# Second attention: scores from groups of 32 rows, two items in one go, and no masked copies of the queries

**Profiler page.** The page is one execution under the profiler, slowest core; times in us unless marked ns, Lnnn a source line. Parts: engine busy times, 40 slices in busy tenths (PEclk is TensorE's granted clock), DMA queues, the critical chain, the costliest instruction groups (busy, mean ns, idle before and its releaser), DMA issues. The chain is left out here.

```text
span 1733.1 us, 28163 instructions
## 1 busy us (share of the span) xinstructions
PE 1537.1 (89%) x9624; PEld 1287.0 (74%) x9624; DVE 1065.6 (61%) x2135; ACT 865.8 (50%) x2808; POOL 691.5 (40%) x696
## 2 busy tenths in 40 slices
PE   5888777899898976877999789999999999999976
PEld 4666666778787865766777577888888888888855
DVE  6787856576868686466666545464645455554554
ACT  5666622576767673025454245364545545363531
POOL 2211040634444424044444266373736455564520
PEclk9999968999999996967999989999999999999996
DMA  3000011000000001014323011010101010101001
GB/s 132 13 14 7 1 43 31 25 19 2 26 1 7 2 1 43 1 49 116 109 73 109 2 61 37 25 36 24 38 23 61 0 61 9 52 12 48 1 13 49
DMA packets 18002, 59.60 MB, mean 34 GB/s; under 512 B 3072, under 2 KB 3328, under 8 KB 15616
## 3 DMA queue, kind: packets, MB, share of 16 engines
q1 hardware_dynamic: 17920, 58.52, 10.5%
HBM read 56.41 MB, written 2.10 MB: 34 GB/s over the span
## 5 line engine op out<-in xcount | busy, mean ns | idle before, releaser
L727 ACT ACTIVATE a_prob<-bank,a_minus_max 128x128 f32<-128x128 f32 x768 | 221.0, 380 | 64.2 <-DVE a_minus_max L839 62.9
L839 DVE TENSOR_REDUCE a_minus_max<-bank 128x4 f32<-128x512 f32 x192 | 130.5, 680 | 70.1 <-PE bank L49 70.1
L1784 ACT ACTIVATE a_prob<-a_prob,a_minus_max 128x128 f32<-128x128 f32 x256 | 99.8, 391 | 128.1 <-DVE a_minus_max L1854 128.1
L49 PE MATMUL bank<-a_wo_hi,a_oT_hi 128*128 128x512 f32 x320 | 135.8, 424 | 14.4 <-DVE a_oT_lo L1860 6.6
L855 DVE TENSOR_TENSOR a_pT_lo<-bank,a_pT_hi 128x512 f16<-128x512 f32 x192 | 131.3, 684 | 26.2 <-ACT a_pT_hi L723 25.6
L723 ACT CAST a_pT_hi<-bank 128x512 f16<-128x512 f32 x192 | 114.3, 595 | 42.5 <-PE bank L620 41.9
L49 PE MATMUL bank<-a_wo_hi,a_oT_lo 128*128 128x512 f32 x320 | 127.6, 399 | 0.0
L49 PE MATMUL bank<-a_wo_lo,a_oT_hi 128*128 128x512 f32 x320 | 127.4, 398 | 0.0
L620 PE MATMUL bank<-consts_sb,a_prob 128*128 128x128 f32 x768 | 116.5, 275 | 0.0
L620 PEld LDWEIGHTS bank<-consts_sb,a_prob 128*128 128x128 f32 x768 | 97.0, 142 | 26.3 <-issue 0.8
L1860 DVE TENSOR_TENSOR a_oT_lo<-bank,a_oT_hi 128x512 fp32r<-128x512 f32 x64 | 44.2, 691 | 105.3 <-ACT a_oT_hi L1790 105.3
(11 more groups left out here) (287 smaller groups left out, 4963.3 us busy)
## 6 DMA issues: line engine op xcount, KB each, us to landing
f_packed<-in_L_packed SPq DMA_DIRECT2D x11, 768.0 KB, 4.9
a_raw<-in_L_wq SPq DMA_DIRECT2D x8, 1024.0 KB, 4.9
a_raw<-in_L_wo SPq DMA_DIRECT2D x8, 1024.0 KB, 4.7
f_scales<-in_L_s SPq DMA_DIRECT2D x22, 256.0 KB, 5.6
a_raw<-in_L_wkv SPq DMA_DIRECT2D x8, 512.0 KB, 3.3
a_w_nat<-in_L_wqkv SPq DMA_DIRECT2D x4, 768.0 KB, 5.4
f_scales<-in_L_s SPq DMA_DIRECT2D x44, 64.0 KB, 4.7
x<-in_x SPq DMA_DIRECT2D x2, 1024.0 KB, 6.6
```

Of the source, the lines that this page charges most:

```text
L49: ins = nc.tensor.matmul(out, stationary[s], moving[m], start=first and n == 0, stop=last and n == 2)
L727: ins = nc.scalar.activation(prob[:, n % 4, h * P:(h + 1) * P], S[n % 2][:, h * P:(h + 1) * P], ACT.Exp, bias=minus_max[:, n % 4, h:h + 1])
L839: nc.vector.tensor_reduce(minus_max[:, n % 4, :], scores, AX.X, ALU.max, negate=True).then_inc(max_ready, 1)
L1784: ins = nc.scalar.activation(prob[:, n % 3, h, :], prob[:, n % 3, h, :], ACT.Exp, bias=minus_max[:, n % 3, h:h + 1], accum_out=sums[:, n % ...
```

**Timings so far.**

| | us |
|---|---|
| median of the timed runs | 1719.79 (1717.01 to 1729.82) |
| the profiled execution's own time (span) | 1733.1 |
| TensorE matmul busy in 400 to 480 us | 72.94 of 80 |
| VectorE busy in 400 to 480 us | 61.59 of 80 |
| ScalarE busy in 400 to 480 us | 57.35 of 80 |
| GpSimd busy in 400 to 480 us | 33.86 of 80 |
| granted TensorE clock in 400 to 480 us | 1.00 |

**Computes.**

```python
def _L1_xattn_ref(q, k, v, Wq, bq, Wk, bk, Wv, bv, interference, amp, Wo, bo):
    # 8 batches of 128 tokens, dm = 512 = H * dk * M, H = 16, dk = 8, M = 4
    def proj(x, W, bias):
        y = (x @ W.T + bias).reshape(b, s, H, dk, M)
        return jnp.transpose(y, (0, 2, 1, 3, 4))
    qh, kh, vh = proj(q, Wq, bq), proj(k, Wk, bk), proj(v, Wv, bv)
    def interfere(x):
        return x + 0.1 * amp[0] * jnp.einsum('bhsdi,hij->bhsdj', x, interference)
    qh, kh, vh = (interfere(qh), interfere(kh), interfere(vh))
    scores = jnp.einsum('bhqdm,bhkdm->bhqkm', qh, kh) / math.sqrt(dk)
    weights = jax.nn.softmax(scores, axis=3)
    out = jnp.einsum('bhqkm,bhkdm->bhqdm', weights, vh)
    out = jnp.transpose(out, (0, 2, 1, 3, 4)).reshape(b, s, dm)
    return out @ Wo.T + bo
```

**Modification.** The queries of the second attention are kept in one unmasked copy, written by ScalarE (high) and VectorE (low) straight from the projection's bank. The masked copies of the queries, on GpSimd and, ahead of the first pass, on ScalarE and VectorE, are gone; those of the keys stay. The scores take only the 32 rows of the item's head from both operands. They are issued for two items at even ticks, pass by pass: pass 0 of item n, pass 0 of item n+1, pass 1 of item n, and so on. Both banks S are written then, so the wait ahead of them is for the exponentials of item n-1. The order of everything else on TensorE, ScalarE and VectorE is as before.

```diff
-        qT = pair("qT", [P, 4 if own_kv else 1, TOK])
+        qT = pair("qT", [P, 1, TOK])
...
-                    masked_copies(g, turn, "q1", g * N + 1)
...
-                        masked_copies(g + 1, turn, "q0", g * N + N // 2)
...
-                            if own_kv:
-                                pe.wait_ge(masked, g * 4 + (2 * half + 4))
-                            elif half == 0:
+                            if own_kv:
+                                pe.wait_ge(masked, g * 2 + (half + 2))
+                            if half == 0:
                                 pe.wait_ge(m_free, before.tile("q0") + 3)
                             else:
                                 pe.wait_ge(m_free, turn.tile("q1") + 3)
-                        pe.wait_ge(p_ready, g * N + (n + 1))
                         tok = slice(b * P, (b + 1) * P)
-                        keys_of = slice(0, 4) if own_kv else slice(4 * s, 4 * s + 4)
-                        split_passes(nc, S[n % 2][:, :].rearrange("p (a t) -> p a t", a=4),
-                                     [x[:, s if own_kv else 0, tok] for x in qT], [x[:, keys_of, tok] for x in kTm],
-                                     True, True).then_inc(s_full, 1)
+                        if own_kv and n % 2 == 0:
+
+                            pe.wait_ge(p_ready, g * N + (n + 2))
+                            for i, (x, y) in enumerate(PASSES):
+                                for u in range(2):
+                                    rows = slice(32 * (s + u), 32 * (s + u + 1))
+                                    ins = nc.tensor.matmul(S[u][:, :].rearrange("p (a t) -> p a t", a=4), qT[x][rows, 0, tok],
+                                                           kTm[y][rows, :, tok], start=i == 0, stop=i == 2)
+                                    if i == 2:
+                                        ins.then_inc(s_full, 1)
...
-                    act.wait_ge(masked, turn.masks(name) + 1)
-                    col = "qk".index(name[0])
-                    nc.scalar.activation(temp[0][:, col, :], bank[:, :], ACT.Identity, bias=bias[:, col:col + 1]).then_inc(m_high, 1)
+                    cols = slice(int(name[1]) * HALF, (int(name[1]) + 1) * HALF)
+                    nc.scalar.activation(qT[0][:, 0, cols], bank[:, :], ACT.Identity, bias=bias[:, 0:1]).then_inc(m_high, 1)
+                elif name[0] == "k" and own_kv:
+                    act.wait_ge(masked, turn.masks(name) + 1)
+                    nc.scalar.activation(temp[0][:, 0, :], bank[:, :], ACT.Identity, bias=bias[:, 1:2]).then_inc(m_high, 1)
...
-                    if own_kv and name[0] in "qk":
+                    if own_kv and name[0] == "k":
                         first_copies(name)
```

More of the change, by code:

```diff
@@ L288, in small_head_attention @@
         kTm = pair("kTm", [P, MASKS, TOK])
-        qT = pair("qT", [P, 4 if own_kv else 1, TOK])
+        qT = pair("qT", [P, 1, TOK])
         wq, wk, wv, wo = pair("wq", [P, KC, P]), pair("wk", [P, KC, P]), pair("wv", [P, KC, P]), pair("wo", [P, D])
         if own_kv:
-            temp = pair("temp", [P, 2, HALF])
+            temp = pair("temp", [P, 1, HALF])
         if own_kv:
@@ L385, in __init__ @@
                 self.high = self.place(lambda x: x[0] != "o" and x != "fb")
-                self.masks = self.place(lambda x: x[0] in "qk")
+                self.masks = self.place(lambda x: x[0] == "k")
         def passes(eng, one):
@@ L475, in masked_copies @@
             def masked_copies(g, turn, name, items):
-                out, masks = (qT, MASKG) if name[0] == "q" else (kTm, MASKM)
-                r, cols = int(name[0] == "k"), slice(int(name[1]) * HALF, (int(name[1]) + 1) * HALF)
+                cols = slice(int(name[1]) * HALF, (int(name[1]) + 1) * HALF)
                 pool.wait_ge(m_free, turn.tile(name) + 3)
                 pool.wait_ge(s_full, items)
-                each = c.consts[:, masks:masks + 4].unsqueeze(2).broadcast_to([P, 4, HALF])
+                each = c.consts[:, MASKM:MASKM + 4].unsqueeze(2).broadcast_to([P, 4, HALF])
                 for part, done in ((0, masking), (1, masked)):
-                    nc.gpsimd.tensor_tensor(out[part][:, :, cols], fp(temp[part][:, r, :]).unsqueeze(1).broadcast_to([P, 4, HALF]), each,
+                    nc.gpsimd.tensor_tensor(kTm[part][:, :, cols], fp(temp[part][:, 0, :]).unsqueeze(1).broadcast_to([P, 4, HALF]), each,
                                             ALU.mult).then_inc(done, 1)
@@ L518, in _ @@
             norm.on_gpsimd(pool)
-            pool.sem_inc(masked, 4)
+            pool.sem_inc(masked, 2)
             if own_kv:
@@ L599, in items @@
                             if g is FIRST and half == 0:
-                                pe.wait_ge(mask_high, 2)
-                                pe.wait_ge(mask_low, 2)
+                                pe.wait_ge(mask_high, 1 if own_kv else 2)
+                                pe.wait_ge(mask_low, 1 if own_kv else 2)
                             if own_kv:
-                                pe.wait_ge(masked, g * 4 + (2 * half + 4))
-                            elif half == 0:
+                                pe.wait_ge(masked, g * 2 + (half + 2))
+                            if half == 0:
                                 pe.wait_ge(m_free, before.tile("q0") + 3)
@@ L607, in items @@
                                 pe.wait_ge(m_free, turn.tile("q1") + 3)
-                        pe.wait_ge(p_ready, g * N + (n + 1))
                         tok = slice(b * P, (b + 1) * P)
-                        keys_of = slice(0, 4) if own_kv else slice(4 * s, 4 * s + 4)
-                        split_passes(nc, S[n % 2][:, :].rearrange("p (a t) -> p a t", a=4),
-                                     [x[:, s if own_kv else 0, tok] for x in qT], [x[:, keys_of, tok] for x in kTm],
-                                     True, True).then_inc(s_full, 1)
+                        if own_kv and n % 2 == 0:
[7 more added lines that the diff above has]
+                                        ins.then_inc(s_full, 1)
+                        elif not own_kv:
+                            pe.wait_ge(p_ready, g * N + (n + 1))
+                            split_passes(nc, S[n % 2][:, :].rearrange("p (a t) -> p a t", a=4), [x[:, 0, tok] for x in qT],
+                                         [x[:, 4 * s:4 * s + 4, tok] for x in kTm], True, True).then_inc(s_full, 1)
                     if under_way(n - 2, g):
@@ L694, in tile @@
                                          scale=SCALE if name == "fq" else 1.0).then_inc(m_high, 1)
-                elif name[0] in "qk" and own_kv:
+                elif name[0] == "q" and own_kv:
                     if name == "q0":
@@ L745, in first_copies @@
             def first_copies(name):
-                out, masks = (qT, MASKG) if name[0] == "q" else (kTm, MASKM)
                 act.wait_ge(m_high, Turn(None).high(name) + 1)
                 for m in range(4):
-                    ins = nc.scalar.activation(out[0][:, m, 0:HALF], fp(temp[0][:, "qk".index(name[0]), :]), ACT.Copy,
-                                               scale=c.consts[:, masks + m:masks + m + 1])
+                    ins = nc.scalar.activation(kTm[0][:, m, 0:HALF], fp(temp[0][:, 0, :]), ACT.Copy,
+                                               scale=c.consts[:, MASKM + m:MASKM + m + 1])
                 ins.then_inc(mask_high, 1)
@@ L809, in tile @@
                         dve.wait_ge(bias_scaled, g + 1)
-                    nc.vector.scalar_tensor_tensor(temp[1][:, col, :], bank[:, :], bias[:, col:col + 1],
-                                                   fp(temp[0][:, col, :]), ALU.add, ALU.subtract).then_inc(m_free, 1)
+                    cols = slice(int(name[1]) * HALF, (int(name[1]) + 1) * HALF)
+                    hi, lo = (x[:, 0, cols] if name[0] == "q" else x[:, 0, :] for x in (qT if name[0] == "q" else temp))
+                    col = "qk".index(name[0])
+                    nc.vector.scalar_tensor_tensor(lo, bank[:, :], bias[:, col:col + 1], fp(hi),
+                                                   ALU.add, ALU.subtract).then_inc(m_free, 1)
                 elif name[0] == "q":
@@ L898, in first_copies @@
             def first_copies(name):
-                out, masks = (qT, MASKG) if name[0] == "q" else (kTm, MASKM)
                 dve.wait_ge(m_free, Turn(None).tile(name) + 3)
                 for m in range(4):
-                    ins = nc.vector.tensor_scalar(out[1][:, m, 0:HALF], fp(temp[1][:, "qk".index(name[0]), :]),
-                                                  c.consts[:, masks + m:masks + m + 1], None, ALU.mult)
+                    ins = nc.vector.tensor_scalar(kTm[1][:, m, 0:HALF], fp(temp[1][:, 0, :]),
+                                                  c.consts[:, MASKM + m:MASKM + m + 1], None, ALU.mult)
                 ins.then_inc(mask_low, 1)
```

**Forecast.** The prediction took the loop of TensorE, VectorE and ScalarE, drained once every two items, as the bound: 97.5 against 85 us a pass, 50 us in four passes, less 3, gives 1767 us. It predicted 1765 us, from 1728 to 1802.

**Outcome.** The kernel became slower: 1847.39 us median of four runs (1832.91 to 1861.02) against 1718.48 us for the kernel before. The profiled execution of the kernel after spans 1837.5 us, 104 us more than that of before.

The account below looks back on a forecast made before the run.

Parts of the forecast that it names:

- the first mechanism: Second attention: both score banks must be empty before a pair of scores starts, so the loop drains once every two items.
- the forecast 45 us: Whole kernel: the slowdown behind the predicted 1765 us, from 50 us more in four passes, less 3 at the start.
- The loop at full clock: Second attention, away from projections: pairs end at T+4.7, or T+5.8 with normalisation; four items take 10.5 us instead of 8.66.
- The projections and the sum: Second attention: eight rounds make 84 us, projections add 13.5 instead of 16; 97.5 against 85 us a pass.
- TensorE's saving: Second attention scores: at best three of six score passes a pair are saved, about 0.7 us.
- The strongest way to the other side: Second attention: short of TensorE, halved score time saves 45 us, drain hides behind projections: 1685 us; faster by over 1% 0.13.
- The other rival: Second attention scores: row groups don't overlap, each pair gets 0.7 us longer, time nears 1800 us; no separate chance given.
- The clock: Second attention: the prediction names no change of TensorE's clock and gives it no term or size.
- The start: Ahead of the first pass: removing the first query copies on ScalarE and VectorE saves about 3 us once.

**Why the prediction was wrong.**

The prediction was 1765 us, from 1728 to 1802, slower with a chance of 0.72. The direction and the first mechanism were right. The kernel took 1847.39 us in the median, and 1839.31 us without its slowest run, 121 us more than the 1718.48 us of the kernel before; the forecast 45 us are less than half of that.

**The causes of the measured time.** The scores of two items are issued at once into both score banks, so they wait for the exponentials of item n-1 instead of n-2, and the loop from TensorE over VectorE and ScalarE runs empty once every two items. That wait alone, put into the kernel before with 128-row scores and one item per tick, made it 68 us slower (1789.79 against 1722.05 us); four items without a projection went from 8.66 to 10.17 us at full clock. At full clock throughout it would cost some 47 to 52 us, an estimate from the pairs that two kernels ran at full clock. The larger part of the loss is TensorE's clock, which fell from 1.00 to 0.69 of full over the second attention. That stage grew by 123.5 us in the traces (336.0 to 459.5), so by the same estimate over 70 us are the low clock's, with about 7 us for three held-up products on VectorE. With 3 or 6 useless matmuls of 512 columns ahead of each pair, which held the clock at 0.95, the kernel after took 1802.08 instead of 1839.31 us, and its stage 407.2 us.

**The loop at full clock: right.** The prediction counted one pair from the end of the exponentials of item n-1, got 4.7 us, 5.8 us where VectorE normalises in between, and 10.5 us for four items. The few full-clock pairs of the kernel after took 4.80 and 5.71 us, and with the filler a round took 10.53 us. In the normalisation it took 0.79 us for the longest product; that is the mean of 30, of which most take 0.38 us, some 0.8, and a few, beside a GpSimd copy, 2.5 to 3.5.

**The projections and the sum: nearly right.** The prediction had 97.5 us for a pass, with 13.5 for the projections, and 50 us for four passes. In the kernel with the small filler the second pass took 105.5 us; without 5.6 us in two pairs behind a held-up product and 1 us of filler in the way it is 98.9 us at full clock, 14.9 of them beside eight rounds of 10.5. With the wait alone a pass took 105.7 us, 99.4 with its four slowed pairs replaced by the same pairs of the first pass. The kernel before had 87.0. That is 12 us more a pass, where the prediction had 12.5; the missing time isn't here.

**TensorE's saving: right, and worth nothing.** The prediction took six score passes to go in the time of three. They do: three steps of two passes, 0.57 us from the first start to the third, and 0.5 us less a pair than in the kernel that pairs 128-row passes. That fits what the Trainium skill, "TensorEngine Tiling (Array Packing)", Key Properties, says of different tiles working in parallel. But a pair wasn't shorter for it: with the wait alone, 128-row scores and one item per tick, the same pairs took 4.63 and 5.54 us. What set the length of a round was the loop; before, TensorE was busy for 7.25 of its 8.66 us, by modelled ends. The strongest way to the other side, 45 us off by shorter scores, would have given 1675 us and not the 1685 written; no such gain came. The other rival, 0.7 us more a pair if the row groups don't overlap, is what the kernel with paired 128-row passes showed (5.33 and 6.22 us).

**The clock: the step that failed.** The sum was made with durations at full clock for a stage that had run at 1.00, and nothing in it asked whether the clock would stay: the low clock stood in it at nothing, without a reason, and cost over 70 us. At 0.50 the same loop is longer at every TensorE step: the round takes 12.76 us instead of 10.5. Dense work suffers more. In the pair with the value projection of the next pass, 15.82 us passed at a clock of 0.50, where the kernel before needs 9.06 us and the kernel with the small filler 9.54 us, both at 1.00. In another pass a value projection began at full clock and ended at half, after two pairs in which TensorE was busy for 11.45 of 13.85 us; in this window TensorE is busy 10.00 of 10 us and the clock (last but two) is 0.53:

```profile
560.00:570.00 10.00, 10.00 (x54) 9.94 (x53) 2.21 (x5) 1.95 (x9) 0.00 (x0) 0.53 0.00 0
```

Idle time is only one of the two things that lowered it. The wait alone, with full 128-row passes, brought the clock of the stage to 0.94, and three of its falls came right behind 3.55 us in which TensorE stood idle. The 32-row scores alone, one item per tick and without the new wait, brought it to 0.80 with TensorE busy for 402 of 408 us, and made the kernel 71 us slower (1795.08 against 1724.47 us), nearly all of it in pairs at low clock. Both together brought it to 0.69. The costs don't add up (68 and 71 us alone, 121 together), and whether the unused rows or the changes between 32 and 128 rows lowered the clock there stays open. The Trainium skill, "TensorE: Matmul & The Clock Gate", What's actually happening, says that the slow state is the default and activity releases it; the filler runs agree, 0.69 without and 0.95 with.

**The start: not shown.** The prediction took off 3 us for the masked queries that are no longer made ahead of the first pass. The first maximum came at 311.39 us against 319.80 in the kernel before, but at 319.96 in the kernel after with the small filler, which has the same start, and at 312.40 in the one with paired 128-row passes, which still makes the masked queries. The difference between executions is larger than the gain.

**What to carry to other kernels.**

Issuing two items at once on two banks turns a ring two deep into one that empties: before counting what the faster engine saves, follow the wait that the pair needs from release to release, through every engine, and again for the ticks that hold other long work. When a change cuts an engine's work or makes it wait, price the loop at half the clock too; if the granted clock falls in the trace, a short filler that fits into the idle time shows much of what the clock costs; one that is too long hides it (1835.39 us against 1802.08 us here). A changed pace also makes work meet that of other engines at other points: with the wait alone, one VectorE product of a pass fell beside a GpSimd copy and took 3.17 us where the same one took 0.78 before, and its pair went from 5.09 to 9.00 us. Passes that use a quarter of the rows are cheap only as long as the clock stays up.

**What was not expected of the hardware.**

- TensorE's clock stayed low in a stretch in which TensorE never paused. With 32-row scores, one item per tick, it fell at 444.83 us, behind a pair with TensorE busy for 4.35 of 5.10 us, and the round from 450.39 to 463.48 us has it busy for 13.09 of 13.09 us at a clock of 0.50; the same sequence with 128-row scores stays at 1.00 with 7.25 of 8.66 us busy.
- A change between 32-row and 128-row passes is a stop. The weight load of the transposes used to start with the last score pass; now it starts 0.32 us behind the start of that pass, with 0.37 us of idle time ahead of it at full clock and 0.65 us at half. The Trainium skill, "TensorEngine Tiling (Array Packing)", Key Properties, says that changing the tiling mode drains TensorE; these rows agree.
- A VectorE product of two SBUF tiles stood still while GpSimd made masked keys:

```profile
456.72 3.60 POOL L482 TENSOR_TENSOR a_kTm_hi<-a_temp_hi,consts_sb 128x2048 fp32r<-128x2048 f32 x1
...
458.11 2.45 DVE L883 TENSOR_TENSOR a_o_sb<-a_o_raw,a_o_inv 128x128 f32<-128x128 f32 x1
```

It takes 0.38 us where nothing is in its way and here 2.45 us, until just behind the end of the GpSimd copy (456.72 + 3.60 = 460.32 us). The kernel before has such cases too (up to 3.48 us). The Trainium skill, "SBUF — State Buffer", Who interferes with whom, says that a VectorE instruction with two SBUF inputs contends with a GpSimd one that reads SBUF; the rows agree. In the paired kernel the next maximum waits behind it: at a clock of 0.50 the pair took 8.89 us in two passes, against 6.83 us for such pairs elsewhere.
